# Layer norms three and four without mean: centring by a matrix, the variance as one sum of squares

## The chip, the core and the metric

The kernel runs on one core of one Trainium2 chip. The metric is device time in microseconds, the median of the runs; lower is better. Five engines work side by side, each in its own order, and wait for each other on semaphores: TensorE (PE in the profile) multiplies matrices, VectorE (DVE) and ScalarE (ACT) work element by element, GpSimd (POOL) too, SyncE (SP) issues the transfers.

## What is computed

The reference takes x (16 batches, 512 nodes, 128 features) through four blocks, each followed by a layer norm without gain or offset:

```python
def _layernorm(x, axis=-1, eps=1e-05):
    m = jnp.mean(x, axis=axis, keepdims=True)
    v = jnp.var(x, axis=axis, keepdims=True)
    return (x - m) / jnp.sqrt(v + eps)
...
    x = _layernorm(x + _L2_gnn_ref(x, adj, ...), axis=-1)
    x = _layernorm(x + _L3_gnn_ref(x, ..., adj, ...), axis=-1)
```

The third block (`_L2_gnn_ref`) is a graph convolution that ends in a batch norm over all batches and nodes. The fourth (`_L3_gnn_ref`) is attention over 256 edges: projections of each edge's two ends, a leaky ReLU, a softmax per source node, a weighted sum, and last a product `Y @ W_out.T`. This case is about the third and the fourth layer norm.

## The kernel before

X stays in SBUF as 128 partitions (nodes of a chunk) by 4 chunks (C), 16 batches (NB) and 128 features (D). The program has four phases; the last, `phase_attention` (861 to 995 us), holds both norms. Its work is a list `order` of items (kind, number), written by `first_part`, `slot(k)` for k from 0 to 17, and `drain`. Each engine walks the same list and does the items that are its own, so the list sets each engine's order. A slot k works on several batches at different depths: T of batch k+5, G of batch k, U of k-1, W of k-2, and for k from 9 on S and P of earlier batches.

The items of one batch n, in the order of its data:

- z: ScalarE applies the batch norm to block three's output (L2320). T: TensorE transposes it, four 128x128 blocks (L2230), and VectorE adds it to X (L2392).
- s3, v3, p3, sh3, ap3, the third norm: VectorE takes the statistics of each of the four chunks (L570), then for a group of one or two batches (`GROUPS3`) five small operations make mean and variance (`variances`, L2402 to L2406); GpSimd raises the variance to the power -0.5 (`roots`, L2500); VectorE makes the shift (L2414); the chunks are scaled and shifted, one to three of the four on VectorE (L2444), the rest on ScalarE (L2348).
- xs, xl: ScalarE rounds X (aXH, L2328), GpSimd makes the rest (aXL, the low part, `low_part`, L78). G: TensorE gathers (L2239). U: projections (L2247, L2250). lr: leaky ReLU on VectorE (L2422). W: scores (L2258). Every four batches a softmax: sc, mx, df on VectorE, ex on ScalarE, at and dn on TensorE (L2266, L2275).
- va, vh, vl: weighted values on GpSimd (L2508), rounded on ScalarE (vah, L2342), low part on GpSimd, for the last four batches on VectorE. S: TensorE scatters (L2284), ScalarE evacuates (aY, L2332). P: the output projection (L2293). R: VectorE adds it to X (L2392).
- s4, v4, p4, sh4, ap4, the fourth norm, as the third, in groups `GROUPS4` of four to one batches; ScalarE does all four chunks of batches 0 to 9, three of 10 to 13, two of 14 and 15, and VectorE the rest. Then SyncE stores the batch.

`own` is a semaphore by which VectorE waits for its own last result (`link`).

Of the kernel before, what the change touches and what calls it, by code (L numbers as in the profile page):

```python
# [6 lines left out]
ALU = mybir.AluOpType  # L7
# [9 lines left out]
P = 128  # L17
# [73 lines left out]
def phase_operators(nc, sh, d):  # L91
# [13 lines left out]
    with ExitStack() as ctx:  # L105
# [105 lines left out]
        def _(pool):  # L211
# [424 lines left out]
def phase_main(nc, sh, d):  # L636
# [6 lines left out]
    with ExitStack() as ctx:  # L643
# [438 lines left out]
        def _(pe):  # L1082
# [922 lines left out]
def phase_attention(nc, sh, d, out):  # L2005
# [8 lines left out]
    with ExitStack() as ctx:  # L2014
# [21 lines left out]
        norms = [(sb(f"n{k}work", [P, 3, NB * C]), sb(f"n{k}scale", [P, NB * C]), sb(f"n{k}shift", [P, NB * C]))  # L2036
                 for k in (3, 4)]
        assert nc.sbuf_base <= sh.outputs_at
        O2, tmp = sh.outputs, sh.A
        norm = sh.norm  # L2040
        names = ("z_done", "pe_dve", "dve_free", "pe_act", "act_free", "sc_mm", "own", "var3", "root3", "shift3",
                 "var4", "root4", "shift4", "x3_dve", "x3_act", "xh_done", "xl_done", "lr_done", "sc_done", "sd_done", "ex_done",
# [6 lines left out]
        def first_part():  # L2049

            return [("z", 0), ("z", 1), ("T", 0), ("z", 2), ("s3", 0), ("v3", 0), ("p3", 0), ("T", 1), ("z", 3), ("s3", 1),
                    ("sh3", 0), ("ap3", 0), ("v3", 1), ("p3", 1), ("T", 2), ("busy", 0), ("z", 4), ("xs", 0), ("xl", 0), ("s3", 2),
                    ("sh3", 1), ("ap3", 1), ("v3", 2), ("p3", 2), ("xs", 1), ("xl", 1), ("T", 3), ("s3", 3), ("v3", 3), ("p3", 3)]

        def slot(k):
# [23 lines left out]
            if 0 <= m - 2 < NB:  # L2079
                items += [("s4", m - 2)] + [("v4", i) for i, (b0, b1) in enumerate(GROUPS4) if b1 == m - 1]  # L2080
# [14 lines left out]
            if k == 0:  # L2095
                items += [("sh3", 2), ("ap3", 2), ("xs", 2), ("sh3", 3), ("ap3", 3)]
            else:
                items += [("xs", 3)] * (k == 1) + [("sh3", i) for i in ready] + [("ap3", k + 3)] * (k + 3 < NB)
# [4 lines left out]
            if t < NB:  # L2103
                items += [("s3", t)] + [("v3", i) for i, (b0, b1) in enumerate(GROUPS3) if b1 == t + 1]
# [13 lines left out]
            for i, (b0, b1) in enumerate(GROUPS4):  # L2118
                if b1 == m - 2:
                    items += [("sh4", i)]  # L2120
# [4 lines left out]
        def drain():  # L2125
# [3 lines left out]
            weighted = [("P", 8), ("P", 9), ("s4", 7), ("R", 8), ("sh4", 1), ("ap4", 4), ("vh", 12), ("S", 11), ("R", 9), ("vl", 12),  # L2129
# [4 lines left out]
            last = [("P", 13), ("ap4", 7), ("S", 15), ("s4", 12), ("v4", 4), ("p4", 4), ("R", 13), ("sh4", 3), ("ap4", 8),  # L2134
# [10 lines left out]
        def chunks3(n):  # L2145

            split = C // 2 if n < 3 else C - 1 if 5 < n < 11 else 1
            return range(0, split), range(split, C)

# [12 lines left out]

        dve_ring, act_ring = {}, {}
# [52 lines left out]
        def _(pe):  # L2216
# [100 lines left out]
        def _(act):  # L2317
# [5 lines left out]
            def split_x(n):  # L2323
                if n >= 2:
                    act.wait_ge(S["pe_act"], act_ring["G", n - 2] + 1)
                act.wait_ge(S["x3_dve"], n + 1)
                act.wait_ge(S["x3_act"], n + 1)
# [16 lines left out]
            def apply(n, k, chunks):  # L2344
                act.wait_ge(S[f"shift{k}"], group_of((GROUPS3, GROUPS4)[k - 3], n) + 1)
                for c in chunks:
                    row, i = sh.X[:, c, n, :], C * n + c
                    ins = act.activation(row, row, ACT.Identity, bias=norms[k - 3][2][:, i:i + 1],  # L2348
                                         scale=norms[k - 3][1][:, i:i + 1])
                return ins  # L2350

            for item in order:
# [15 lines left out]
                elif kind == "ap3":  # L2368
                    apply(n, 3, chunks3(n)[1]).then_inc(S["x3_act"], 1)
                elif kind == "ap4":  # L2370
                    apply(n, 4, chunks4(n)[1]).then_inc(S["x4_act"], 1)

        @block.vector
        def _(dve):
# [19 lines left out]
            def row_stats(item):  # L2394
                dve.wait_ge(S["dve_free"], dve_ring[item] + 1)
                return norm.take_stats(dve, item[1])

            def variances(rows, work):

                stats = norm.stats[:, rows, :]  # L2400
                a, b, c = (work[:, k, rows] for k in range(3))
# [192 lines left out]
```

## Time and profile before

| | |
|---|---|
| median of 3 runs | 994.72 us (994.46 to 996.04) |
| the profiled execution | span 994.9 us; no separate time is given for it, it is taken as the span |
| PE busy | 933.1 us (94%) |
| DVE busy | 664.6 us (67%) |
| ACT busy | 546.2 us (55%) |
| POOL busy | 311.3 us (31%) |
| mean granted TensorE clock | 0.983 of full speed |

Busy shares are averages over the span; the phases have different limits. In a timeline an operation's time is its own, from start to end, and the next one in line may start before it ends, so the distance between two starts is what it costs its engine. In brackets stands how long the engine was idle before it, and what ended that.

### The profile page before, as it was taken

Reading aid. Unit: us, or ns where it says so; the run is one execution under the profiler, and the core shown is the slowest. Engines: PE = TensorE matmul, PEld = TensorE weight load, DVE = VectorE, ACT = ScalarE, POOL = GpSimd, SP = SyncE. Lnnn points to the kernel's source line nnn. Section 1 sums busy time; section 2 is a strip of 40 time slices with the busy share of each in tenths; the row PEclk is TensorE's granted clock in tenths of the full one; section 3 lists DMA queues with packets and bytes.
Section 4 is the critical chain, followed back from the end, with each engine's and each line's share of the span. In section 5 each row is a group of like instructions: output and inputs, shape, how many; then the busy total and the mean of one; then the engine's idle time right before and its main releaser. Section 6 shows DMA issues by size and latency. Waiting matters only on the chain. (4 is left out here: it accounts for less than half of the span.)

```text
span 994.9 us, 14572 instructions
## 1 busy us (share of the span) xinstructions
PE 933.1 (94%) x5202; PEld 801.6 (81%) x5202; DVE 664.6 (67%) x1628; ACT 546.2 (55%) x1136; POOL 311.3 (31%) x289
## 2 busy tenths in 40 slices
PE   7999998999999999999999999899989999978993
PEld 5689987899998898998889899788778974556773
DVE  7665444445647657665755775598887877788867
ACT  2042314764636565554656564557677648475667
POOL 3011222331233234223323333224333230155663
PEclk9999999999999999999999999999999999999998
DMA  8040011001010100101010010301010000000014
GB/s 227 2 82 22 2 43 64 22 22 43 1 44 1 43 22 1 43 2 43 1 43 22 3 42 1 125 1 56 14 39 22 1 1 1 0 1 1 1 43 127
DMA packets 33994, 31.62 MB, mean 32 GB/s; under 512 B 8450, under 2 KB 28034, under 8 KB 33924
## 3 DMA queue, kind: packets, MB, share of 16 engines
q1 hardware_dynamic: 32900, 30.64, 10.0%
q8 instruction: 41, 0.67, 0.3%
q14 instruction: 29, 0.24, 0.1%
q10 hardware_dynamic: 960, 0.07, 0.1%
q0 software_dynamic: 64, 0.00, 0.0%
HBM read 22.83 MB, written 7.87 MB: 31 GB/s over the span
## 5 line engine op out<-in xcount | busy, mean ns | idle before, releaser
L1368 ACT ACTIVATE gates<-psum,gbias 128x256 f32<-128x256 f32 (+2 forms) x312 | 159.2, 565 | 70.5 <-PE psum L67 66.1
L65 PE MATMUL psum<-LS,WI 128*128 128x256 f32 (+2 forms) x312 | 104.1, 334 | 8.8 <-ACT gates L1368 6.2
L78 POOL TENSOR_TENSOR LS<-A,LS 128x512 fp32r<-128x512 f32 (+2 forms) x44 | 48.6, 1105 | 177.5 <-ACT LS L1353 177.4
L67 PE MATMUL psum<-LS,WI 128*128 128x256 f32 (+2 forms) x312 | 102.9, 330 | 0.0
L66 PE MATMUL psum<-LS,WI 128*128 128x256 f32 (+2 forms) x312 | 102.9, 330 | 0.0
L78 POOL TENSOR_TENSOR LS<-Hodd,LS 128x512 fp32r<-128x512 f32 (+2 forms) x44 | 48.3, 1097 | 153.2 <-ACT LS L1353 153.2
L78 DVE TENSOR_TENSOR yl<-psum,yh 128x512 fp32r<-128x512 f32 x58 | 39.6, 689 | 65.5 <-ACT yh L1310 43.9
L78 POOL TENSOR_TENSOR XSl<-X,XSh 128x512 fp32r<-128x512 f32 x32 | 43.0, 1344 | 107.0 <-ACT XSh L1305 107.0
L65 PE MATMUL psum<-B2h,LT2h 128*128 128x256 f32 x256 | 72.7, 284 | 1.0 <-DVE X L1481 1.0
L65 PEld LDWEIGHTS psum<-LS,WI 128*128 128x128 f32 x312 | 59.2, 190 | 17.4 <-POOL LS L78 10.2
L67 PE MATMUL psum<-B2h,LT2l 128*128 128x256 f32 x256 | 72.4, 283 | 0.0
L66 PE MATMUL psum<-B2l,LT2h 128*128 128x256 f32 x256 | 72.4, 283 | 0.0
L1375 ACT ACTIVATE tc<-cell 128x512 f32<-128x512 f32 (+2 forms) x88 | 45.2, 514 | 48.1 <-DVE cell L1664 26.9
L66 PEld LDWEIGHTS psum<-LS,WI 128*128 128x128 f32 x312 | 59.3, 190 | 5.0
L67 PEld LDWEIGHTS psum<-LS,WI 128*128 128x128 f32 x312 | 59.4, 190 | 4.2
L65 PE MATMUL psum<-LS,WH 128*128 128x256 f32 (+2 forms) x192 | 60.1, 313 | 0.0
L66 PE MATMUL psum<-LS,WH 128*128 128x256 f32 (+2 forms) x192 | 59.9, 312 | 0.0
L67 PE MATMUL psum<-LS,WH 128*128 128x256 f32 (+2 forms) x192 | 59.8, 312 | 0.0
L65 PE MATMUL psum<-Eh,yh 128*128 128x384 f32 x168 | 56.6, 337 | 0.0
L67 PE MATMUL psum<-Eh,yl 128*128 128x384 f32 x168 | 56.3, 335 | 0.0
L66 PE MATMUL psum<-El,yh 128*128 128x384 f32 x168 | 56.2, 335 | 0.0
L570 DVE BATCH_NORM_STATS2 nstats<-X 128x6 f32<-128x128 f32 x256 | 54.9, 278 | 0.5
(379 smaller groups left out, 2699.8 us busy)
## 6 DMA issues: line engine op xcount, KB each, us to landing
WI<-lstm_weights SPq DMA_DIRECT2D x14, 512.0 KB, 3.6
WH<-lstm_weights SPq DMA_DIRECT2D x11, 512.0 KB, 4.6
X<-in_x SPq DMA_DIRECT2D x16, 256.0 KB
out<-X SPq DMA_DIRECT2D x16, 256.0 KB, 2.3
lstm_weights<-WI SPq DMA_DIRECT2D x4, 512.0 KB, 3.2
lstm_weights<-WH SPq DMA_DIRECT2D x3, 512.0 KB, 2.7
A<-in_adj SPq DMA_DIRECT2D x4, 256.0 KB, 4.4
z_A<-in_adj SPq DMA_DIRECT2D x1, 1024.0 KB, 5.3
```

Of the source, the lines that this page charges most:

```text
L65: pe.matmul(out, lhs[0], rhs[0], start=start, stop=False)
L66: pe.matmul(out, lhs[0], rhs[1], start=False, stop=False)
L67: return pe.matmul(out, lhs[1], rhs[0], start=False, stop=stop)
L78: return eng.tensor_tensor(out, full, high.bitcast(F32), ALU.subtract)
L570: return dve.bn_stats(self.stats[:, bass.ds(self.sh.C * n + c, 1), :], self.sh.X[:, c, bass.ds(n, 1), :])
L1368: act.activation(gates[:, gate, 0:n], sh.psum[:, gate, 0:n], ACT.Tanh if gate == G else ACT.Sigmoid, bias=gbias[:, p_ - 1, gate:gate + 1]) ...
L1375: act.activation(tcs[:, 0:n], cell[:, s % 2, 0:n], ACT.Tanh).then_inc(S["tanh_done"], 1)
```

## The change

A matrix `centre`, the identity minus 1/128 in every place, is made once on GpSimd. A product with it takes the mean off 128 features. X comes out of the second norm with mean zero, so for the third norm it is enough to centre what is added: T becomes four products with `centre` instead of four transposes. For the fourth norm `centre` is multiplied into the last weight matrix once (item wt). Then the mean is zero, and the variance of a row is the sum of its squares over 128: VectorE does one `tensor_tensor_reduce` per chunk (scale 1/128, start value EPS), which writes the squares to a scratch tile and the sum to n3power or n4power. The five small operations, the shift and their waits are gone. The third norm's scaling moves wholly to VectorE, as one operation of 128x512 with the scale spread over each chunk; ScalarE's scaling of the fourth norm is a copy with a scale and no shift.

```diff
+            pool.wait_ge(S["idn"], 1)
+            pool.tensor_scalar(sh.centre[:, :], sh.ident[:, :], -1.0 / P, None, ALU.add)
...
-                for k in range(3 if i else 2 * J):
+                for k in range(2 if i else 2 * J):
                     ins = pe.transpose(bank(n)[:, k * P:(k + 1) * P], bn["aw" if i else "wn"][:, k, :], sh.ident[:, :])
+                if i:
+                    ins = pe.matmul(bank(n)[:, 2 * P:3 * P], bn["aw"][:, 2, :], sh.centre[:, :], start=True, stop=True)
...
-            return [("z", 0), ("z", 1), ("T", 0), ("z", 2), ("s3", 0), ("v3", 0), ("p3", 0), ("T", 1), ("z", 3), ("s3", 1),
+            return [("z", 0), ("z", 1), ("T", 0), ("z", 2), ("s3", 0), ("p3", 0), ("T", 1), ("z", 3), ("s3", 1),
...
-                    ins = pe.transpose(dve_bank(("T", n))[:, cols], tmp[:, n % QB, cols], sh.ident[:, :])
+                    ins = pe.matmul(dve_bank(("T", n))[:, cols], tmp[:, n % QB, cols], sh.centre[:, :], start=True,
+                                    stop=True)
...
-            def apply(n, k, chunks):
-                act.wait_ge(S[f"shift{k}"], group_of((GROUPS3, GROUPS4)[k - 3], n) + 1)
+            def apply(n, chunks):
+                act.wait_ge(S["root4"], group_of(GROUPS4, n) + 1)
                 for c in chunks:
                     row, i = sh.X[:, c, n, :], C * n + c
-                    ins = act.activation(row, row, ACT.Identity, bias=norms[k - 3][2][:, i:i + 1],
-                                         scale=norms[k - 3][1][:, i:i + 1])
+                    ins = act.activation(row, row, ACT.Copy, scale=norms[1][1][:, i:i + 1])
...
+            def mean_squares(item, k, groups):
+
+                n, used = item[1], squared.index((k, item[1])) % 3
                 dve.wait_ge(S["dve_free"], dve_ring[item] + 1)
-                return norm.take_stats(dve, item[1])
...
+                for c in range(C):
+                    row, i = sh.X[:, c, n, :], C * n + c
+                    ins = dve.tensor_tensor_reduce(squares[:, used, c, :], row, row, 1.0 / D, EPS, ALU.mult, ALU.add,
+                                                   norms[k - 3][0][:, i:i + 1])
+                if any(n + 1 == b1 for _, b1 in groups):
+                    ins.then_inc(S[f"var{k}"], 1)
...
+            def apply(n, k, groups, chunks):
+                dve.wait_ge(S[f"root{k}"], group_of(groups, n) + 1)
+                rows = sh.X[:, chunks.start:chunks.stop, n, :]
+                scale = norms[k - 3][1][:, C * n + chunks.start:C * n + chunks.stop]
+                return dve.tensor_tensor(rows, rows, scale.unsqueeze(2).broadcast_to([P, len(chunks), D]), ALU.mult)
```

VectorE's order in slots 3 and 4, from the first scaling of a group to its end (X is added to from psum at L2392, lr is the leaky ReLU, nstats the statistics). Before:

```order
L2444 TENSOR_SCALAR X<-X,n3scale,n3shift 128x128 x3
L570 BN_STATS nstats<-X 128x6 x4
L2422 SCALAR_TENSOR_TENSOR lr<-aUV 128x256
L2392 TENSOR_TENSOR X<-psum,X 128x4x128
L2444 TENSOR_SCALAR X<-X,n3scale,n3shift 128x128 x3
L570 BN_STATS nstats<-X 128x6 x4
L2402 TENSOR_TENSOR n3work<-nstats 128x8
L2403 SCALAR_TENSOR_TENSOR n3work<-nstats 128x8
L2404 TENSOR_TENSOR n3work<-nstats 128x8
L2405 SCALAR_TENSOR_TENSOR n3work<-n3work 128x8
L2406 SCALAR_TENSOR_TENSOR n3work<-n3work 128x8
```

In the changed kernel, at the same place, from the last chunk of one batch's squares to the first of the next (the two ISA rows are the product and the readout of its sum):

```order
L2394 ISA squares,n3power<-X 128x128
L2394 ISA n3power 128x1
L2404 SCALAR_TENSOR_TENSOR lr<-aUV 128x256
L2386 TENSOR_TENSOR X<-psum,X 128x4x128
L2427 TENSOR_TENSOR X<-X,n3scale 128x4x128
L2394 ISA squares,n3power<-X 128x128
L2394 ISA n3power 128x1
```

Each statistic has become a pair, four pairs a batch, the scalings one operation, and nothing stands behind the second batch's squares.

ScalarE's last items, from batch 14's evacuation on (aY) to the branch. Before:

```order
L2332 ACTIVATE aY<-psum 128x512
L2342 ACTIVATE vah<-va 128x256
L2348 ACTIVATE X<-X,n4shift,n4scale 128x128 x4
L2332 ACTIVATE aY<-psum 128x512
L2348 ACTIVATE X<-X,n4shift,n4scale 128x128 x24
L2014 UNCONDITIONAL_BRANCH
```

And in the changed kernel:

```order
L2329 ACTIVATE aY<-psum 128x512
L2339 ACTIVATE vah<-va 128x256
L2345 ACTIVATE X<-X,n4scale 128x128 x4
L2329 ACTIVATE aY<-psum 128x512
L2345 ACTIVATE X<-X,n4scale 128x128 x24
L2018 UNCONDITIONAL_BRANCH
```

The order and the counts are the same; one operand is gone.

## Rows read from the trace of the kernel before

**Rows 1.** Busy time by stage: length, a column for each engine, granted clock, DMA share, GB/s.
```profile
870.00:880.00 10.00, 7.26 (x37) 5.65 (x38) 9.54 (x43) 6.94 (x14) 4.53 (x5) 1.00 0.00 0
...
940.00:950.00 10.00, 10.00 (x55) 7.56 (x55) 7.52 (x20) 4.99 (x10) 5.50 (x8) 1.00 0.00 1
...
980.00:995.00 15.00, 3.04 (x20) 2.67 (x20) 9.99 (x47) 11.48 (x30) 4.51 (x4) 0.70 0.60 173
```

**Rows 2.** Timeline of VectorE (DVE), six slots: start, us, line, operation, idle before.
```profile
878.99 0.35 DVE L2402 TENSOR_TENSOR n3work<-nstats 128x8 f32<-128x8 f32 x1
...
886.07 1.26 DVE L2402 TENSOR_TENSOR n3work<-nstats 128x8 f32<-128x8 f32 x1
...
889.75 1.26 DVE L2414 SCALAR_TENSOR_TENSOR n3shift<-n3work,n3scale 128x8 f32<-128x8 f32 x1 [0.93 <-POOL n3scale L2500]
891.05 0.86 DVE L2444 TENSOR_SCALAR X<-X,n3scale,n3shift 128x128 f32<-128x128 f32 x3
891.82 0.86 DVE L570 BATCH_NORM_STATS2 nstats<-X 128x6 f32<-128x128 f32 x4
892.60 0.41 DVE L2422 SCALAR_TENSOR_TENSOR lr<-aUV 128x256 f32<-128x256 f32 x1
892.93 0.68 DVE L2392 TENSOR_TENSOR X<-psum,X 128x512 f32<-128x512 f32 x1
893.53 1.69 DVE L2444 TENSOR_SCALAR X<-X,n3scale,n3shift 128x128 f32<-128x128 f32 x3
...
896.03 0.17 DVE L2402 TENSOR_TENSOR n3work<-nstats 128x8 f32<-128x8 f32 x1
896.12 0.17 DVE L2403 SCALAR_TENSOR_TENSOR n3work<-nstats 128x8 f32<-128x8 f32 x1
...
896.40 0.17 DVE L2405 SCALAR_TENSOR_TENSOR n3work<-n3work 128x8 f32<-128x8 f32 x1
896.61 0.17 DVE L2406 SCALAR_TENSOR_TENSOR n3work<-n3work 128x8 f32<-128x8 f32 x1
...
907.38 0.17 DVE L2402 TENSOR_TENSOR n3work<-nstats 128x8 f32<-128x8 f32 x1
```

**Rows 3.** Timeline of GpSimd (POOL), two of these slots.
```profile
886.00 1.30 POOL L78 TENSOR_TENSOR aXL<-X,aXH 128x512 fp32r<-128x512 f32 x1 [3.11 <-ACT aXH L2328]
887.97 1.75 POOL L2500 TENSOR_TENSOR n3scale<-n3work,const 128x8 f32<-128x8 f32 x1 [0.67 <-DVE n3work L2406]
```

**Rows 4.** Timeline of TensorE (PE): one slot, a transpose group, a projection.
```profile
886.95 0.60 PE L2230 MATMUL psum<-ident,A 128*128 128x128 f32 x4
...
890.84 0.60 PE L2230 MATMUL psum<-ident,A 128*128 128x128 f32 x4
891.28 0.60 PE L2247 MATMUL psum<-aZ,z_aWT 128*128 128x256 f32 x2
...
925.25 1.16 PE L2293 MATMUL psum<-z_aWT,aY 128*128 128x128 f32 x8
926.17 0.48 PE L2239 MATMUL psum<-z_GZ,aXH 128*128 128x512 f32 x1
```

**Rows 5.** Groups by line and form, 858 to 995 us: busy us, mean ns.
```profile
L2320 ACT ACTIVATE A<-O,bsh,bsc 128x512 f32<-128x512 f32 x16 | 12.4, 801 | 9.9 <-PEq L1864 9.9
...
L2328 ACT ACTIVATE aXH<-X 128x512 fp32r<-128x512 f32 x16 | 9.9, 621 | 0.2
```

**Rows 6.** Timeline of ACT, the end.
```profile
982.26 9.43 ACT L2348 ACTIVATE X<-X,n4shift,n4scale 128x128 f32<-128x128 f32 x24
```

**Rows 7.** Granted TensorE clock (last but two columns) in stretches of 1 us.
```profile
863.00:864.00 1.00, 0.97 (x5) 0.52 0.00 0
...
911.00:912.00 1.00, 1.00 (x4) 0.50 0.00 0
```

**Rows 8.** Timeline of ScalarE (ACT), batch 0 of the fourth norm.
```profile
955.70 1.65 ACT L2348 ACTIVATE X<-X,n4shift,n4scale 128x128 f32<-128x128 f32 x4 [1.64 <-DVE n4shift L2414]
957.25 0.41 ACT L2342 ACTIVATE vah<-va 128x256 fp32r<-128x256 f32 x1
```

More of the change, by code:

```diff
@@ L2035, in phase_attention @@
         val = sb("val", [P, QB, K, D], F32R)
-        norms = [(sb(f"n{k}work", [P, 3, NB * C]), sb(f"n{k}scale", [P, NB * C]), sb(f"n{k}shift", [P, NB * C]))
-                 for k in (3, 4)]
+        norms = [(sb(f"n{k}power", [P, NB * C]), sb(f"n{k}scale", [P, NB * C])) for k in (3, 4)]
+        squares = sb("squares", [P, 3, C, D])
         assert nc.sbuf_base <= sh.outputs_at
         O2, tmp = sh.outputs, sh.A
-        norm = sh.norm
-        names = ("z_done", "pe_dve", "dve_free", "pe_act", "act_free", "sc_mm", "own", "var3", "root3", "shift3",
-                 "var4", "root4", "shift4", "x3_dve", "x3_act", "xh_done", "xl_done", "lr_done", "sc_done", "sd_done", "ex_done",
+        names = ("z_done", "pe_dve", "dve_free", "pe_act", "act_free", "sc_mm", "own", "var3", "root3",
+                 "var4", "root4", "x3_done", "xh_done", "xl_done", "lr_done", "sc_done", "sd_done", "ex_done",
                  "soft", "va_done", "va_hi", "va_lo", "x4_dve", "x4_act", "stored")
@@ L2103, in slot @@
             if t < NB:
-                items += [("s3", t)] + [("v3", i) for i, (b0, b1) in enumerate(GROUPS3) if b1 == t + 1]
+                items += [("s3", t)]
             if 0 <= m < NB:
@@ L2161, in low_on_dve @@
             return n >= NB - QB
+        squared = [(int(item_[0][1]), item_[1]) for item_ in order if item_[0] in ("s3", "s4")]
         dve_ring, act_ring = {}, {}
@@ L2392, in added @@
                 dve.tensor_tensor(x, by_chunk(dve_bank(item)), x, ALU.add).then_inc(S["dve_free"], 1)
-            def row_stats(item):
+            def mean_squares(item, k, groups):
+                n, used = item[1], squared.index((k, item[1])) % 3
                 dve.wait_ge(S["dve_free"], dve_ring[item] + 1)
-                return norm.take_stats(dve, item[1])
-            def variances(rows, work):
-                stats = norm.stats[:, rows, :]
-                a, b, c = (work[:, k, rows] for k in range(3))
-                dve.tensor_tensor(b, stats[:, :, 1], stats[:, :, 4], ALU.subtract)
-                dve.scalar_tensor_tensor(c, stats[:, :, 2], D * EPS, stats[:, :, 5], ALU.add, ALU.add)
-                link(dve.tensor_tensor(a, stats[:, :, 1], stats[:, :, 4], ALU.add))
-                link(dve.scalar_tensor_tensor(b, b, 0.25, b, ALU.mult, ALU.mult))
-                return dve.scalar_tensor_tensor(b, c, 1.0 / D, b, ALU.mult, ALU.add)
-            def rows_of(groups, g):
-                return slice(C * groups[g][0], C * groups[g][1])
-            def shifts(k, g, rows):
-                work, scale, shift = norms[k - 3]
-                dve.wait_ge(S[f"root{k}"], g + 1)
-                dve.scalar_tensor_tensor(shift[:, rows], work[:, 0, rows], -0.5, scale[:, rows], ALU.mult, ALU.mult)\
-                    .then_inc(S[f"shift{k}"], 1)
+                for c in range(C):
[4 more added lines that the diff above has]
+                    ins.then_inc(S[f"var{k}"], 1)
             def leaky(n):
@@ L2439, in attention @@
                     .then_inc(S["dve_free"], 1)
-            def apply(n, k, chunks):
-                for c in chunks:
-                    row, i = sh.X[:, c, n, :], C * n + c
-                    ins = dve.tensor_scalar(row, row, norms[k - 3][1][:, i:i + 1], norms[k - 3][2][:, i:i + 1],
-                                            ALU.mult, ALU.add)
-                return ins
+            def apply(n, k, groups, chunks):
[3 more added lines that the diff above has]
+                return dve.tensor_tensor(rows, rows, scale.unsqueeze(2).broadcast_to([P, len(chunks), D]), ALU.mult)
             for item in order:
@@ L2496, in roots @@
             def roots(k, groups, g):
-                work, scale, _ = norms[k - 3]
+                power, scale = norms[k - 3]
                 rows = slice(C * groups[g][0], C * groups[g][1])
                 pool.wait_ge(S[f"var{k}"], g + 1)
-                pool.tensor_tensor(scale[:, rows], work[:, 1, rows], sh.const[:, sh.ROOT, 0:rows.stop - rows.start],
+                pool.tensor_tensor(scale[:, rows], power[:, rows], sh.const[:, sh.ROOT, 0:rows.stop - rows.start],
                                    ALU.pow).then_inc(S[f"root{k}"], 1)
```

52 lines of the change are left out of this document (17 added, 35 removed), and 7 rows, old and new, of tables (last, weighted).

## The prediction, made before the changed kernel ran

> **What bounds it now.** I read the stages by windows first, then the chain that ended last, then each engine's timeline over the last phase (861 to 995 us of a 994.9 us span). Everything before 861 us is untouched except for one small operation on GpSimd early on, where it waits, and one transpose that becomes a product; both cost nothing I can see. In the last phase the bound changes three times [rows 1]: to about 926 us VectorE is full (9.54 of 10 us) and TensorE waits; from 926 to 955 TensorE is full and VectorE waits; at the end ScalarE runs 24 scalings in a row and VectorE is two thirds busy beside it. The chain of waits follows these three in the same order.
>
> The VectorE stage repeats every two slots (one group of two batches). The pair from 886.07 to 896.03 us takes 9.96 us [rows 2]. Three things in it matter. First, the group's root on GpSimd takes 1.75 us [rows 3] and VectorE idles 0.93 us for it. Second, VectorE operations with two SBUF inputs, and the scalings, stand still while GpSimd streams a low part: L2402 needs 0.17 us at 896.03 and 1.26 us at 886.07, where GpSimd began a low part 0.07 us earlier; the shift (L2414) behind the root takes 1.26 us too, as GpSimd starts the next low part when the root ends [rows 2, 3], and three scalings at 893.53 take 1.69 instead of 0.86. Third, the statistics are not hit by this: four take 0.86 us wherever they stand.
>
> **What the change costs and gives, per piece.**
>
> *Sum of squares.* Each statistic becomes two VectorE instructions, a 128x128 product with two SBUF inputs and a readout of one column. Neither is in the trace. Four statistics hold VectorE 0.78 us (891.82 to 892.60), so 0.195 us from start to start. The two-input operation at L2422 holds it 0.33 us for 256 columns (892.60 to 892.93) [rows 2], 0.13 more for twice the columns, so I price the product as a statistic, 0.195. The readout lies between two rows: short operations in line start 0.09 us after each other (896.03, 896.12), short ones that wait for the one before start 0.21 us apart (896.40, 896.61) [rows 2]. If the readout queues, a block costs 0.28 us; if it waits for the product's end and the next product for it, 0.31 + 0.21 = 0.52 (L2422's 0.42 is 0.09 over its hold; a product so is 0.28, and 0.03 for the signal). I take 0.28, since nothing in the program waits between the two. Four blocks: 1.1 us for 0.78 (0.34 more); the upper end, 2.1.
>
> The Trainium skill (VectorE: DVE Perf Modes, Two Vector instructions with no wait between them) lists an accumulator output as two instructions, each held only when a start quadrant changes; all start in the first here, so by it the low end holds.
>
> *Variance and shift.* The five small operations take 0.75 us per group from 896.03, 17 times, and a shift each. Gone. But the shift also stood in the stall behind the root, and the scaling, now the first to need the root, will stand there instead. So only the 0.75 and the rows' own 0.1 are saved, 0.85 per group.
>
> *Scaling of norm three.* VectorE did 1, 2 or 3 chunks at 0.26 each (three from 891.05 to 891.82); now one 128x512 operation with two SBUF inputs, 0.6 us (L2392, 892.93 to 893.53) [rows 2]. Near zero on average (27 chunks were 7.0 us, 14 batches are 8.4). ScalarE loses 35 scalings, which it had idle time for.
>
> *Transpose as product.* Four transposes hold TensorE 0.44 us (890.84 to 891.28), four products of the same size 0.92 (925.25 to 926.17), since each fp32 product is two records [rows 4]: +0.48 us for each of 16 batches, at half clock double. In the VectorE-bound slots it fits just: from transpose to transpose without idle time is 3.89 us (886.95 to 890.84) [rows 4], so 4.37 now, 8.7 a pair.
>
> *Scaling of norm four.* ScalarE loses the shift operand. With two operands 128x512 takes 801 ns, with none 621 [rows 5]: 90 ns an operand. So 24 scalings at the end, 9.43 us [rows 6], lose 24 x 0.09 = 2.2 us, if scales and output keep up.
>
> **The sum, by stage.**
> - 861 to 880: TensorE's clock is at the 1.2 GHz level around 863 to 866 us [rows 7], so the first three groups cost near 1.8 us where they cost 0.9, 2.7 in all, of which VectorE's adds and squares cover about 1.1; five batches of squares add 1.7. Against these 3.3, four variances leave VectorE, 4 x 0.75 = 3.0. +0.3.
> - 880 to 915, pair by pair: root and its latency 1.9 (0.93 of work under it), stall behind it 1.3, scaling 0.6, squares 1.1, leaky 0.33, add 0.6, second stall 0 to 1.3 (0.8 taken), scaling 0.6, squares 1.1: 8.3 us, so TensorE's 8.7 sets the pace. Before, from L2402 to L2402: 7.1, 9.96, and 11.35 with the softmax in it [rows 2]. The first loses 1.6; the second gains 1.2; the third, with VectorE as its bound, changes by 0.2 at most. The pair after 907.38 had TensorE at 1.2 GHz near 911 us [rows 7]; there the variance's 0.75 may come through. 1.6 - 1.2 - 0.7 = -0.3.
> - 915 to 931: TensorE is full, three batches add 3 x 0.48 = +1.4.
> - 931 to 955: TensorE-bound with no transposes; the extra VectorE work has 1 to 2 us of idle per slot as cover. 0. Without that cover it would be 0.34 per slot, 1.7.
> - 955 to 967: four scalings stand on ScalarE ahead of each vah, 1.55 us (955.70 to 957.25) [rows 8], and the next low part and product wait for vah. Three such cycles x 4 x 0.09 = -1.1.
> - 967 to 982: the shift and four scalings ahead of vah go (-0.7); VectorE's squares then meet GpSimd's weighted values and give part back. -0.4.
> - End: -2.2, as worked out above.
>
> 0.3 - 0.3 + 1.4 - 1.1 - 0.4 - 2.2 = -2.3 us: 994.9 - 2.3 = 992.6 of span; the runs' median lies 0.2 under this profile's span, so **992.4 us**. 0.2% (2.0 us) is about what a measurement here can tell from no change.
>
> **Rivals.**
> 1. *The readout waits (slower).* Fourteen batches' squares lie on the path (11 in norm three, one ahead of a softmax's denominators, two before the last low parts), 56 blocks, so 2.3 / 56 = 0.04 us more per block, 0.32 instead of 0.28, and the gain is gone. At 0.39 (the readout waits, the next product doesn't) it is 56 x 0.11 = +6.2, 998.6 us; at 0.52, 56 x 0.24 = +13.4, 1005.8. For it: a sum ends only with the last element. Against: nothing in the program waits there. Chance 0.22.
> 2. *The product runs at half rate (slower).* If a second fp32 input beside a sum costs half the rate, a 128-column product takes as long as L2422 for 256 columns, 0.42 us [rows 2], 0.13 more than a 128-column operation: 56 x 0.13 = +7.3, 999.7 us. L2422 has both inputs fp32 in SBUF and gains a column per cycle like L2392 (0.27 us more for 256 more), so without a sum there is no half rate here. Chance 0.06.
>    The Trainium skill (Vector Engine (DVE) Microarchitecture Reference, Points that are easy to get wrong) says that this two-input family halves its throughput with two SBUF sources other than bf16, since no port is left for the accumulator. L2422 is of that family, and the trace disagrees where no sum is kept; with one no row shows it.
> 3. *More stalls.* The squares are two-input operations where the statistics were immune. I counted one and a half low parts per pair; if the weighted values and their low parts on GpSimd (from 913 us on) meet squares too, and all of it lands on the path, +2 to +4: 994.4 to 996.4. Chance 0.18.
> 4. *The end is not ScalarE's.* Output takes 173 GB/s over the last 15 us [rows 1] and VectorE is two thirds busy there; if stores or VectorE's squares pace the end, the 2.2 us shrink to 0.5: 994.1. Chance 0.13.
> 5. *More is gained.* If TensorE no longer idles ahead of 911 us, the 3.7 us at 1.2 GHz go and give 1.8; with the three late products hidden too (1.4), 989.2. Chance 0.09.
>
> **Numbers.** Forecast 0.32, its own range 990.5 to 994 (each of the six terms may be off by 0.5 to 1). Rivals in order 0.22, 0.06, 0.18, 0.13, 0.09. Faster than 992.7 are rival 5 (0.09), seven tenths of the forecast (0.23) and, where two pieces offset, parts of 3 and 4 (0.08): 0.40. Slower than 996.7 are rivals 1 and 2, less a readout only a little late (0.25), and the top of rival 3 (0.04): 0.29. Same 0.31. The range leaves out the upper half of rival 1 and little below: 989 to 1000.
>
> **What would show it.** Readouts starting 0.2 us after their product and products 0.09 after those, right; readouts after the product's end, rival 1. A product of 0.41 us: rival 2. Scalings of norm four on ScalarE 390 ns alone and 0.30 between starts. Products of T 0.92 us a group. Stalls of 1.3 us inside squares where low parts run: rival 3. G of batches 1 to 8 starting within 1 us of before; G of batch 11 about 1.5 later; the first of the last 24 scalings near 982; the last store issued 2 us earlier. The forecast fails first by the price of a block, since 56 of them lie on the path.

## The result and the profile after

The changed kernel took 988.3 us (median of 4 runs, 987.63 to 988.91) against 995.38 before, a ratio of 0.9928 with a 95% interval of [0.9915, 0.9942]: 7.1 us faster. The forecast was 992.4 us, with a range down to 989.0. The direction was right, the size too small, and the time lies just below the range.

To see where the time went I measure from the phase's first z (ScalarE's L2320, now L2318) to fixed points: the start of the four reciprocals that end the softmaxes (inverse, on VectorE), the start of the last low part on VectorE, and the end of the span. The first z starts at 861.45 us before and at 859.17 after; the 2.28 us ahead of it are not the change's work (e1, e2 and e10 below). Within the phase it is 133.45 us before and 127.03 after, 6.4 us less:

| stretch, up to | before | after | difference | forecast |
|---|---|---|---|---|
| first reciprocal | 51.38 | 48.43 | -2.95 | 0.0 |
| second reciprocal | 20.45 | 19.95 | -0.5 | +1.4 |
| third reciprocal | 21.72 | 22.40 | +0.7 | 0.0 |
| fourth reciprocal | 12.02 | 11.60 | -0.4 | -1.1 |
| last low part | 13.03 | 11.70 | -1.3 | -0.4 |
| end | 14.85 | 12.95 | -1.9 | -2.2 |
| sum | 133.45 | 127.03 | -6.4 | -2.3 |

The forecast's stages (861 to 915, 915 to 931, 931 to 955, 955 to 967, 967 to 982 us, end) stand beside the stretch that each of them fills. From the third reciprocal on the forecast came out in total: -3.7 us, measured -3.7. The miss lies ahead of it: +1.4 forecast, -2.8 measured.

First the block of squares. VectorE's timeline of the changed kernel, in the slot that answers to [rows 2] (start, us, engine, line, operation):

```profile
886.62 1.77 DVE L2427 TENSOR_TENSOR X<-X,n3scale 128x512 f32<-128x512 f32 x1
888.31 0.28 DVE L2394 CUSTOM_DVE_ANT_0 squares<-X 128x128 f32<-128x128 f32 x1
888.52 0.08 DVE L2394 DVE_READ_ACCUMULATOR2_ANT n3power<- 128x1 f32 x1
888.52 0.28 DVE L2394 CUSTOM_DVE_ANT_0 squares<-X 128x128 f32<-128x128 f32 x1
888.73 0.08 DVE L2394 DVE_READ_ACCUMULATOR2_ANT n3power<- 128x1 f32 x1
888.73 0.28 DVE L2394 CUSTOM_DVE_ANT_0 squares<-X 128x128 f32<-128x128 f32 x1
...
889.16 0.41 DVE L2404 SCALAR_TENSOR_TENSOR lr<-aUV 128x256 f32<-128x256 f32 x1
890.20 0.69 DVE L2386 TENSOR_TENSOR X<-psum,X 128x512 f32<-128x512 f32 x1 [0.62 <-PE psum L2227]
890.80 1.53 DVE L2427 TENSOR_TENSOR X<-X,n3scale 128x512 f32<-128x512 f32 x1
```

Products start every 0.21 us, and a readout starts at the same instant as the next product. Four blocks take 0.85 us (888.31 to 889.16), where statistics took 0.78 and I had priced 1.1. The readout neither waits nor queues, and the product shows no half rate: it is 0.28 us long, where rival 2 had 0.41. Rivals 1 and 2 are dead. The Trainium skill (Vector Engine (DVE) Microarchitecture Reference, Points that are easy to get wrong) says that the scalar-tensor-tensor family halves its throughput with two SBUF sources other than bf16. The leaky ReLU is of that family, with two fp32 sources in SBUF, and the trace disagrees: 128 columns of a product, 256 of the leaky ReLU and 512 of the addition, which has only one source in SBUF, take 0.28, 0.41 and 0.69 us, 0.13 or 0.14 for each 128 more. Whether the product, which the profile calls CUSTOM_DVE_ANT_0, belongs to the family no row says. The Trainium skill (VectorE: DVE Perf Modes, Two Vector instructions with no wait between them) has an accumulator output as two instructions that are held only when a start quadrant changes; the trace agrees, as none of them was held.

In the last row but one VectorE waits 0.62 us for TensorE. From the phase's start to the first reciprocal it waits 7.2 us ahead of this addition, where it was 2.1 before. The windows of the changed kernel that answer to [rows 1] (length, busy time of PE, PEld, DVE, ACT, POOL, granted clock, DMA share, GB/s):

```profile
880.00:890.00 10.00, 7.97 (x45) 6.06 (x45) 8.73 (x32) 4.92 (x9) 5.01 (x4) 1.00 0.00 0
890.00:900.00 10.00, 10.00 (x58) 7.73 (x56) 8.66 (x26) 6.11 (x10) 5.08 (x4) 1.00 0.01 2
900.00:910.00 10.00, 10.00 (x60) 7.92 (x58) 9.01 (x29) 4.47 (x9) 5.10 (x6) 1.00 0.00 1
910.00:920.00 10.00, 10.00 (x55) 7.91 (x54) 8.02 (x23) 6.29 (x13) 8.50 (x11) 1.00 0.01 2
```

TensorE is full from 890 us on, as the forecast said for these pairs (8.7 us each): G of batches 3 to 7 starts at 882.79, 887.15, 891.50, 895.86 and 900.22 us, 4.36 us apart. Its timeline shows T as priced, 0.90 us a group (889.10 to 890.00; 0.44 for the transposes of [rows 4]):

```profile
889.10 1.06 PE L2227 MATMUL psum<-centre,A 128*128 128x128 f32 x8
890.00 0.60 PE L2245 MATMUL psum<-aZ,z_aWT 128*128 128x256 f32 x2
```

Around the first softmax VectorE is the bound. Three operations of its timeline, first before, then after (sco opens the softmax, exT is what TensorE's denominators wait for):

```profile
901.81 0.41 DVE L2471 TENSOR_TENSOR sco<-psum,lg 16x256 f32<-16x256 f32 x1
908.98 0.18 DVE L2431 COPY exT<-psum 128x32 f32<-128x32 f32 x1
912.83 0.34 DVE L2435 RECIPROCAL inverse<-psum 128x32 f32<-128x32 f32 x1
```

```profile
897.92 0.41 DVE L2445 TENSOR_TENSOR sco<-psum,lg 16x256 f32<-16x256 f32 x1
904.36 0.19 DVE L2413 COPY exT<-psum 128x32 f32<-128x32 f32 x1 [0.25 <-PE psum L2264]
907.60 0.35 DVE L2417 RECIPROCAL inverse<-psum 128x32 f32<-128x32 f32 x1
```

Less the 2.28 us of head start, sco comes 1.6 us earlier, exT 2.3 and the reciprocal 2.95. Most of the 0.73 us between sco and exT is the five small operations (907.38 to 908.04 us before, 0.66). The 0.6 behind exT have two parts: before, shift and three scalings took VectorE 2.06 us (909.99 to 912.05), the one scaling takes 1.70 (905.05 to 906.75); and VectorE gets the root 0.69 us behind exT's start, where it was 1.01.

The end, in ScalarE's timeline, answers to [rows 6]: 7.10 us for the 24 scalings instead of 9.43, 0.295 from start to start, 388 ns each where 90 ns less than before was forecast.

```profile
975.45 7.10 ACT L2345 ACTIVATE X<-X,n4scale 128x128 f32<-128x128 f32 x24
```

### The profile page after: what moved, and what is told of

Its sections match the earlier page's. It is cut to its first block and busy times, and to the rows that moved or that the text cites. A ratio compares the mean times of both kernels' runs of the same rounds, so it can differ in the third digit from the quotient of the medians.

```text
span 986.2 us, 14674 instructions
## 1 busy us (share of the span) xinstructions
PE 935.8 (95%) x5267; PEld 806.7 (82%) x5267; DVE 656.3 (67%) x1639; ACT 528.3 (54%) x1101; POOL 314.4 (32%) x290
## 5 line engine op out<-in xcount | busy, mean ns | idle before, releaser
L65 PEld LDWEIGHTS psum<-B2h,LT2h 128*128 128x128 f32 x256 | 49.0, 192 | 1.7 <-DVE X L1485 1.2
```

The costliest lines, as they stand in the source:

```text
L65: pe.matmul(out, lhs[0], rhs[0], start=start, stop=False)
```

## The experiments

There are twelve runs, two of them of kernels already seen, each against the kernel before on the same chip. Times are medians; ratios are to before, with 95% intervals. Medians of different runs can come from different chips, so differences within the phase stand beside them.

**e1, the kernel before once more; e2, the matrices alone.**

> The kernel before, unchanged, profiled a second time. In its first profile TensorE ran at the 1.2 GHz level from about 12.7 to 16.7 us, in that of the changed kernel it did not, and everything after stands 2.3 us earlier there. If that stretch comes and goes from run to run, some executions here have a span near 992.6 us and some near 994.9, or this profile has none; if it belongs to the kernel before, all spans are near 994.9 and the stretch is there again.

> The kernel before with the matrix centre in SBUF, its operation on GpSimd and the product that makes the last weights, nothing else. Theory 'chance': the 2.3 us ahead of 861 us have nothing to do with the change, time as before within 1 us (ratio 0.999 to 1.001). Rival 'placement': the new operation or the shifted addresses cause them, then every execution is 2.3 us faster (ratio 0.9977) and TensorE is at full clock from 12 to 17 us.

```diff
+        sh.centre = sb("centre", [P, P])
...
+            pool.tensor_scalar(sh.centre[:, :], sh.ident[:, :], -1.0 / P, None, ALU.add)
...
+                    ins = pe.matmul(bank(n)[:, 2 * P:3 * P], bn["aw"][:, 2, :], sh.centre[:, :], start=True, stop=True)
```

e1: 995.5 us, ratio 0.9992 [0.9983, 1.0001]; e2: 995.38 us, 0.9991 [0.9979, 1.0002]. The matrices are worth nothing measurable, and 'placement' is out. Over all runs, executions of the unchanged kernel took 991.1 to 998.0 us, with mean granted clocks of 0.992 to 0.982. Windows of the kernel before's first profile, of its second, and of the changed kernel show part of why: stretches at the 1.2 GHz level come and go.

```profile
12.00:16.00 4.00, 3.63 (x11) 2.40 (x11) 3.43 (x7) 1.99 (x5) 1.60 (x8) 0.64 1.15 295
908.00:912.00 4.00, 3.39 (x16) 2.52 (x17) 3.13 (x8) 1.18 (x3) 3.02 (x2) 0.85 0.00 0
912.00:916.00 4.00, 4.00 (x18) 2.98 (x17) 3.50 (x12) 1.61 (x4) 1.60 (x3) 0.72 0.00 0
```

```profile
12.00:16.00 4.00, 3.60 (x8) 2.48 (x9) 3.75 (x7) 1.68 (x4) 1.41 (x8) 0.66 1.20 292
908.00:912.00 4.00, 3.49 (x19) 2.61 (x20) 3.13 (x9) 1.09 (x3) 3.02 (x2) 1.00 0.02 4
912.00:916.00 4.00, 3.74 (x21) 2.77 (x20) 3.86 (x19) 1.71 (x4) 1.61 (x3) 1.00 0.00 0
```

```profile
12.00:16.00 4.00, 3.99 (x18) 2.86 (x17) 4.00 (x9) 1.36 (x3) 1.48 (x9) 1.00 1.17 308
912.00:916.00 4.00, 4.00 (x24) 2.99 (x23) 2.45 (x3) 2.41 (x5) 4.00 (x6) 1.00 0.02 4
```

In the second profile of before the clock is full from 908 to 916 us, and yet the second reciprocal comes 71.66 us after the first z, against 71.83 with the slow stretch: the stretch near 911 us cost 0.2. That takes the ground from rival 5, which gave it 1.8 us.

The head start of 2.28 us is the luck of an execution, not of the change. Over all profiles the first z starts at 859.2 to 861.5 us in the kernel before and its variants and at 859.0 to 860.7 in the changed kernel and its variants. The stretch at 12 us is in both profiles of before and in those of e2, e4 and e5, not in the others, but it isn't the whole cause. e10, the changed kernel again, has no such stretch in its granted clock, and yet its first z starts at 860.58, 1.4 us later than in the first profile. Its products there start 0.43 us apart at first, where those of the first profile start 0.23 apart (13.22, 13.45):

```profile
12.00:16.00 4.00, 4.00 (x13) 3.21 (x13) 4.00 (x9) 1.02 (x3) 1.63 (x9) 1.00 1.20 294
13.98 0.63 PE L442 MATMUL psum<-LT0h,Ll 128*128 128x512 f32 x1
14.41 0.63 PE L444 MATMUL psum<-LT0l,Lh 128*128 128x512 f32 x1
```

A third stretch, at 861 us, does bear on the change. It is in both profiles of before and both of the changed kernel, but not in those of e2 and e11. Up to the first reciprocal e2 differs from the kernel before only in the matrix and one product early on, and e11 from the changed kernel in nothing. Without it the kernel before needs 51.41 us to the first reciprocal (e2), with it 51.38. The changed kernel needs 46.79 (e11) and 48.43: its first 24 product records of T take 1.63 us longer in the stretch. First the changed kernel, then e11:

```profile
860.03 4.57 PE L2227 MATMUL psum<-centre,A 128*128 128x128 f32 x24 [1.80 <-ACT A L2318]
```

```profile
859.82 2.94 PE L2227 MATMUL psum<-centre,A 128*128 128x128 f32 x24 [1.80 <-ACT A L2318]
```

So the change gives 6.4 us within the phase where this stretch falls, and by these two profiles 8.1 where it doesn't (133.47 in e2, 125.34 in e11).

I also compare at equal mean clock. At 0.987 and 0.988, 37 executions of before average 993.1 us of span, and 8 of the changed kernel (e10's among them) 987.0: 6.1 us, which fits the 6.4 within the phase.

**e9, the third norm's shift alone.** This one settles the miss.

> The kernel before without the shift of the third norm alone: no L2414, the scalings take the scale only and wait for the root. The mean is then not taken off in the third norm. Statistics, small operations, transposes and the fourth norm are as before. The prediction said that the shift gives only its own 0.1 us, as the scaling then stands in the stall behind the root instead: within 0.7 us of before. Theory 'shift': the stall of 1.26 us held up the shift and then three scalings behind it; scalings that run into the stall themselves and ScalarE's that start at the root's end lose less, about 1 us a pair in three pairs ahead of the first softmax's reciprocal, which then starts near 48.5 us after the first z and not 51.4; 2 to 3.5 us faster.

```diff
-                elif kind == "sh3":
-                    shifts(3, n, rows_of(GROUPS3, n))
...
+                    if k == 3:
+                        ins = dve.tensor_scalar(row, row, norms[0][1][:, i:i + 1], None, ALU.mult)
```

(ScalarE's scalings of this norm lose the shift operand too, and both engines wait for the root instead.) 990.49 us, ratio 0.9951 [0.9936, 0.9966]: 4.7 us faster with everything else as before, more than either theory gave. VectorE's timeline in the slot of [rows 2]:

```profile
884.97 0.68 DVE L2395 TENSOR_TENSOR X<-psum,X 128x512 f32<-128x512 f32 x1
886.59 1.71 DVE L2448 TENSOR_SCALAR X<-X,n3scale 128x128 f32<-128x128 f32 x3 [0.93 <-POOL n3scale L2504]
888.22 0.86 DVE L570 BATCH_NORM_STATS2 nstats<-X 128x6 f32<-128x128 f32 x4
```

From the root's end to the next statistics VectorE needs 1.63 us; with the shift it was 2.07 (889.75 to 891.82 [rows 2]). The stall is still there, but only the first scaling stands in it; before, the shift stood in it, and then came three scalings. The rest is on ScalarE. What the trace of the kernel before answers when asked about the shift's line (for the third norm 10 shifts of 150 to 1258 ns, for the fourth 7):

```profile
who waited for it (us, times):
  ACT X L2348: 18.4, 10
```

ScalarE sat 18.4 us, in ten waits over both norms, until a shift was there, 14.8 of them in eight waits of the third norm; without it its scalings start when the root ends. How the gain divides between the two engines no run separates. From the first z to the first reciprocal e9 takes 46.79 us, 4.6 less than before, and from there on the distance grows to 6.0 us at the second reciprocal and stays near 5.4. (Its profile had no slow stretch of the clock at 861 us, as before's had; but e2's had none either, and it took 51.41. At a mean clock of 0.988 three executions of e9 average 988.2 us of span against 992.7 of before, 4.5 less.)

**e5, statistics and small operations back.**

> The changed kernel, but each variance again from four statistics and the five small operations (0.75 us a group), with their waits; no shift. The result is the same. In the changed kernel the first softmax's reciprocal starts 48.4 us after the phase's first z, in two profiles of the kernel before 51.4. Theory 'small operations': the gain ahead of it is the small operations on VectorE's way to the root, so they bring it back to 50.5 to 51.5 and the time to 990.5 to 991.5 us. Rival 'shift': the gain is the shift and the stall it stood in, which stays away here: 49 or less, time within 1 us of 988.3. As I had priced the squares (0.28 us a block for 0.195) the statistics would even give 0.34 us a batch back and the time would fall to 986 to 988.

```diff
-                for c in range(C):
-                    row, i = sh.X[:, c, n, :], C * n + c
-                    ins = dve.tensor_tensor_reduce(squares[:, used, c, :], row, row, 1.0 / D, EPS, ALU.mult, ALU.add,
-                                                   norms[k - 3][0][:, i:i + 1])
+                ins = sh.norm.take_stats(dve, n)
+                for b0, b1 in groups:
+                    if n + 1 == b1:
+                        link(ins)
+                        variances(slice(C * b0, C * b1), k).then_inc(S[f"var{k}"], 1)
```

993.12 us, ratio 0.9986 [0.9974, 0.9998]: 4.8 us above the changed kernel, more than expected; 4.2 within the phase, and 3.6 of span at mean clocks of 0.987 and 0.988. The first reciprocal comes after 49.82 us, 1.4 later than in the changed kernel (half of what the small operations were to explain; the shift explains the rest), the last stretches are 1.0 and 1.7 longer. The 1.0 is not all the edit's: this profile has a stretch at the 1.2 GHz level from 964.7 to 968.1 us, which the changed kernel's has not. The 1.7 at the end was a surprise, since ScalarE's cheap scalings are in this kernel. Its timeline:

```profile
979.41 5.06 ACT L2346 ACTIVATE X<-X,n4scale 128x128 f32<-128x128 f32 x17
984.72 2.39 ACT L2346 ACTIVATE X<-X,n4scale 128x128 f32<-128x128 f32 x7 [0.25 <-POOL n4scale L2477]
```

ScalarE now waits for a root. Each group's small operations delay it: the root of batches 13 and 14 starts 5.84 us after the last low part (983.05 and 977.21), in the changed kernel 4.50 (977.75 and 973.25).

**e4, the shift operand back on ScalarE.**

> The changed kernel with ScalarE's scaling of the fourth norm given a shift operand again, a column of zeros; the result is the same. As predicted: 90 ns for each of the 24 last scalings (2.2 us), 1.1 in the three cycles behind 955 us and part of 0.4: 3.5 us, 991.8 us. Rival 'the end is not ScalarE's': stores or VectorE pace the end, 989 to 989.8 us.

```diff
-                    ins = act.activation(row, row, ACT.Copy, scale=norms[1][1][:, i:i + 1])
+                    ins = act.activation(row, row, ACT.Identity, bias=nothing[:, 0:1],
+                                         scale=norms[1][1][:, i:i + 1])
```

990.48 us, ratio 0.9937 [0.9924, 0.9950]: +2.2 us by the medians and 2.1 within the phase (the ratios alone would give 0.9), between the forecast's 3.5 and the rival's 0.7 to 1.5. The 24 scalings take 9.33 us again:

```profile
977.11 9.33 ACT L2346 ACTIVATE X<-X,nothing,n4scale 128x128 f32<-128x128 f32 x24
```

The end is 1.65 us longer than in the changed kernel, the two stretches ahead of it 0.3 and 0.2. So of the forecast's 1.1 for the cycles behind 955 us only 0.2 belongs to the operand. Together with e5: either edit alone leaves the end at 14.6 to 14.7 us, where it was 14.85; only both bring it to 12.95. The two gains at the end must not be added to each other.

**e3 and e7, T from both sides.**

> The changed kernel with T as four transposes again; the mean is then not taken off what is added for the third norm, all else is done. Theory 'as predicted': the products cost 1.4 us between 915 and 931 us, so 986.9 us. Theory 'hidden': VectorE's saved work made the gain and the products are covered by it, 988.3 within 0.7. Theory 'clock': the products keep TensorE busy and so its clock up; with transposes the stretch at 1.2 GHz near 911 us comes back and the time is 990 or more.

> The kernel before with the two centring products (T and the last weights) and nothing else of the change; statistics, shifts and scalings are all as before, and the result is the same. As predicted T's product costs 0.48 us for 16 batches where TensorE is full or at 1.2 GHz: +0.3 and +1.4, 997.2 us against 995.5. Rival 'clock': a busier TensorE keeps its clock and the time is within 0.7 us of before. Rival 'gain from T': the first softmax's reciprocal comes before 50 us after the first z, which would say that T and not VectorE moved it.

```diff
-                    ins = pe.matmul(dve_bank(("T", n))[:, cols], tmp[:, n % QB, cols], sh.centre[:, :], start=True,
-                                    stop=True)
+                    ins = pe.transpose(dve_bank(("T", n))[:, cols], tmp[:, n % QB, cols], sh.ident[:, :])
```

(The diff is e3's, on the changed kernel; e7 has the opposite one, with e2's, on the kernel before.) e3: 988.23 us, ratio 0.9917 [0.9902, 0.9933], the changed kernel's median. e7: 997.29 us, ratio 1.0023 [1.0009, 1.0037], +2.2 us, where +1.7 was forecast. Within the phase, e3 is 1.0 us ahead of the changed kernel at the first reciprocal and at the two behind it, then loses 2.1 us before the last low part; e7 is 1.1 us behind at the first, 2.8 at the second and 3.5 at the third. So the product costs at least 1.0 us in this program (e3's profile has a slow stretch of the clock at 882 us that the changed kernel's has not), ahead of the first reciprocal, where TensorE sets the pace of the pairs, and nothing between 915 and 931 us, where the forecast put its 1.4. In the kernel before it cost 3.5 within the phase (of that profile; its slow stretch of the clock from 908 to 916 us was the longest seen there, granted 0.54 and 0.61). That e3's median is not lower goes with what it loses late and with its clock: 0.981 to 0.987 in its six executions, 0.986 and more in ten of the changed kernel. The late loss falls together with a stretch at the 1.2 GHz level from 960 to 967 us (e6 below). 'Clock' is not confirmed as it was put: a slow stretch did come, at 882 us and not at 911, but e3 was still a microsecond ahead behind it.

**e6, the scaling of norm three split as before.**

> The changed kernel with the third norm's scaling split as before: one to three chunks on VectorE as one operation, the rest on ScalarE as copies with a scale. The result is the same. As predicted the move to VectorE is worth nothing: 988.3 within 0.5. Rival 'stall': on VectorE the scaling stands still while GpSimd streams (1.09 us on average for 0.68), so with less of it there the time falls by 1 us or more. Rival 'latency': ScalarE starts its chunks late and the rounding of X waits for them: 1 us or more slower.

```diff
-                    apply(n, 3, GROUPS3, range(0, C)).then_inc(S["x3_done"], 1)
+                    apply(n, 3, GROUPS3, chunks3(n)[0]).then_inc(S["x3_done"], 1)
...
+                elif kind == "ap3":
+                    apply(n, chunks3(n)[1], 3).then_inc(S["x3_act"], 1)
```

987.2 us, ratio 0.9929 [0.9905, 0.9954]. The first reciprocal comes 1.6 us earlier than in the changed kernel (46.82 us after the first z). That part of the change, which the forecast put near zero, costs 1.6 us there, as 'stall' said. From the second reciprocal on the lead is 1.2 us. 2.4 us are lost again up to the last low part, so the median hides it. That loss is not the split's: e12 has the split too and takes 11.61 and 11.67 us for the two stretches in which e6 takes 12.26 and 13.43. What e6's profile has there, like e3's, is TensorE at 1.2 GHz. First e6, then e12:

```profile
960.00:967.00 7.00, 7.00 (x30) 6.61 (x31) 3.88 (x20) 2.84 (x11) 4.38 (x6) 0.51 0.27 77
```

```profile
960.00:967.00 7.00, 6.17 (x44) 5.63 (x45) 4.68 (x29) 3.85 (x13) 4.92 (x7) 1.00 0.25 75
```

Three of e6's six executions have a mean clock of 0.989 and spans of 983.2 to 983.9 us, the other three 0.983 to 0.985 and 986.9 to 989.8.

**e8, the squares twice.**

> The changed kernel with each sum of squares done twice, the second to a tile of its own; the result is the same. A batch then costs VectorE 0.85 us more. If 56 blocks lie on the path, as I had counted, the time rises by 56 x 0.213 = 12 us, 1000 us. If VectorE has 1.0 us of idle time in the pairs ahead of the softmaxes and 1 to 2 us a slot behind 926 us, as the profile after shows, only the batches beside the softmaxes and the last ones count (about 16 blocks beside softmaxes 0 and 1, 8 ahead of the last low parts, some at the end): 5 to 7 us, 993.5 to 995.5.

```diff
+                    dve.tensor_tensor_reduce(again[0][:, used, c, :], row, row, 1.0 / D, EPS, ALU.mult, ALU.add,
+                                             again[1][:, k - 3, i:i + 1])
```

1011.56 us, ratio 1.0164 [1.0141, 1.0187]: +23 us, far above both expectations. 128 more blocks are 27 us of VectorE, and nearly all of it lands. Two rows show why the 56 blocks that I counted were no bound:

```profile
887.27 1.34 DVE L2397 CUSTOM_DVE_ANT_0 squares<-X 128x128 f32<-128x128 f32 x1
...
895.87 0.69 DVE L2387 TENSOR_TENSOR X<-psum,X 128x512 f32<-128x512 f32 x1 [3.25 <-PE psum L2228]
```

```profile
890.00:900.00 10.00, 10.00 (x42) 7.90 (x41) 6.01 (x37) 3.09 (x6) 3.03 (x2) 0.72 0.00 0
```

Longer squares run into GpSimd's streams (1.34 us for 0.28), TensorE idles behind them (busy 4.40 of 10 us from 880 to 890), falls to 1.2 GHz (granted 0.72 in the window above) and then keeps VectorE waiting 3.25 us. Of each added block 0.18 us lands (23.3 over 128). If a waiting readout landed in the same share on the 128 blocks of the changed kernel, an estimate, rival 1 would have cost 12 or 26 us and not the 6 or 13 that I gave it.

**e10 to e12, the changed kernel again and two that go further.**

> The changed kernel, unchanged, once more. Its profile took 11.7 us from the last softmax's reciprocal to the last low part on VectorE, where the profiles of the kernels with transposes and with split scalings took 13.8 and 13.4 and the kernel before 13.0. If 11.7 belongs to the kernel, it is there again within 0.3; if it is chance in how GpSimd's streams fall, it comes out anywhere from 11.7 to 13.5. Time 988.3 within 1.

> The changed kernel with two chunks instead of one of batches 10 to 13 scaled on VectorE in the fourth norm. The result is the same. ScalarE's last 24 scalings become 20: if ScalarE alone paces the end, 4 x 0.295 = 1.2 us less, 987.1. If VectorE, which gets 4 chunks (0.8 us) ahead of its last scaling, or the stores pace it, within 0.4 of the changed kernel.

> The changed kernel with the third norm's scaling split between VectorE and ScalarE as before the change, and two chunks of batches 10 to 15 on VectorE in the fourth. The result is the same. The split gave 1.1 us in the median and some 2.5 at equal granted clock, the last scalings should give 1.2: 985 to 986 us. If the split's gain is lost again in the stretch behind the last softmax, as its profile showed, 986.5 to 988.

```diff
-            split = 0 if n < 10 else 1 if n < NB - 2 else C // 2
+            split = 0 if n < 10 else C // 2
```

(The diff is e11's; e12 has it and e6's.) e10: 989.19 us, ratio 0.9925 [0.9901, 0.9949]; the late stretch is 11.67 us again, so it belongs to the program. e11: 987.73 us, ratio 0.9926 [0.9908, 0.9944]. Its profile has 20 scalings at the end, 5.94 us instead of 7.10, and still 12.94 us from the last low part to the end; its last scaling ends 4.8 us ahead of the end of the span, the changed kernel's 3.7. The stores fill that time. The transfers' activity in 12 us up to just behind the end, first the changed kernel (975 to 987 us), then e11 (973 to 985; 40 slices each, busy tenths and GB/s):

```profile
DMA  0899100009982998999999999999999999300000
GB/s 0 253 285 287 50 0 0 0 26 292 294 253 65 295 292 224 295 285 266 301 285 285 294 271 302 270 292 294 272 282 300 280 295 288 96 0 0 0 0 0
```

```profile
DMA  0499500006993899999799999999999999800000
GB/s 0 143 295 288 147 0 0 0 0 207 294 288 86 242 268 297 292 285 270 195 273 314 282 256 317 283 254 326 280 253 317 289 285 295 236 9 0 0 0 0
```

Both move mostly 250 to 300 GB/s, without a pause, over the last 21 full slices (6.3 us). The fourth norm's end has passed from ScalarE to the stores. That no other engine paces it is argued from these rows, not tested by a run. e12: 986.34 us, ratio 0.9904 [0.9886, 0.9922], the fastest median of all, 2 to 3 us under the changed kernel's two medians, with intervals that overlap. Within the phase it is 1.2 us under the changed kernel: it keeps the split's lead, and its late stretch is 11.67 us, not e6's 13.43.

## Why the prediction fell short

**The shift of the third norm: the step that failed.** "The scaling, now the first to need the root, will stand there instead. So only the 0.75 and the rows' own 0.1 are saved, 0.85 per group." e9 shows 4.7 us for the shift alone. The sentence is right about the stall and wrong about what stood behind it: a scaling that stands in the stall does its work there, whereas the shift had brought 0.1 us of its own and put scalings behind it on two engines. So the shift was worth 4.7 us in the kernel before, not 0.1. In the changed kernel no run brings it back alone; but e5, which has the statistics and small operations back and not the shift, has its first reciprocal 1.6 us ahead of before (49.82 against 51.38), in spite of the product of T and the moved scaling. I counted VectorE's instructions and did not ask who waited for the shift; the trace of before would have answered.

**The softmax pair.** "The third, with VectorE as its bound, changes by 0.2 at most" missed for the same reason. From G of batch 3 to G of batch 8 it was 25.14 us before (884.99 to 910.13) and 22.92 after (882.79 to 905.71). The pairs paced by TensorE came out at the forecast 8.7.

**T's three late products, +1.4.** Nothing of it showed between 915 and 931 us; TensorE's cost was 1.0 or more and lay ahead of 908 us (e3). The size per group was right (0.90 us).

**The block of squares.** 0.213 us, not 0.28. At 56 blocks that is 3.8 us of VectorE that the forecast charged too much, much of it inside pairs that TensorE paces. The long operation on VectorE for norm three, priced near zero, took 1.6 back at the first reciprocal and 1.2 from the second on (e6).

**Behind 955 us** the sum was right, -3.7, by luck, as its terms were not: the cycles gave 0.4 for 1.1, the stretch ahead of the last low part 1.3 for 0.4 (up to 1.0 of it is the fourth norm's small operations, by e5), the end 1.9 for 2.2. The condition "if scales and output keep up" held only because the small operations went too (e4, e5).

**The base.** I took the span of 994.9 us as the time and placed the forecast by the median of 994.72. Runs are 1.8 to 2.5 us above their spans, and that profile was an execution with mean clock 0.983, where more than half had 0.987 or 0.988. What this shifts in the forecast's level is the 0.7 us to the median of 995.38 that the result was compared with, not its difference.

**Rivals.** 1 and 2 fell with the readouts. 3 (more stalls) exists in rows, squares of 0.83 and 1.38 us at 909.94 and 916.33 us, and did not decide. 4 was wrong for this change and describes the next one (e11). 5 named the right sign and the wrong cause (e1).

**Open.** Why TensorE falls to 1.2 GHz at 960 us in e3 and e6 and not in the changed kernel, e11 and e12 isn't shown, nor why the third stretch takes 21.7 us in the kernel before and e2, 24.0 in e8 and 22.4 in all others. The parts add up to about the whole (-4.5 for the shift at equal clock, +1.0 for T, +1.6 for the moved scaling, -4.2 for statistics and small operations within the phase: -6.1 against -6.1 to -6.4). That is weak support: they were taken out of different programs, the last two would be 1.2 and 3.6 by the other measures above, and e4's 2.1 for the operand stands outside the sum, because the end's share hangs on e4's part and e5's together.

## What to carry to other kernels

Before pricing a small instruction at its own length, ask the trace who waits for it: one that stands right behind a wait for another engine, and ahead of work on two, costs what it delays. Gains at a place where several chains end together don't add; take each one out alone before crediting it. And profile both kernels twice before explaining a stretch: here neither the 2.3 us ahead of the phase nor the slow stretch of the clock at 911 us was the change's doing, and the one at 861 us hid 1.6 us of the gain.

## What the runs showed of the hardware

- A sum kept beside a product costs VectorE 0.02 us more than a statistic of the same block: the readout (0.07 to 0.08 us) runs under the next product.
- VectorE's squares stand still while GpSimd streams, up to 1.38 us (916.33 us), where statistics did not (in the kernel before eight take 1.64 us from 877.32 us, 0.2 from start to start, across a low part from 878.05 to 879.32). The single-input scaling of e9 stalled as well (1.71 us for three). The Trainium skill (SBUF — State Buffer, SBUF: two separate sides) has the shared port pair taken by GpSimd or by a VectorE operation that has two SBUF inputs or runs in a 2-port perf mode, the loser blocked whole; the trace agrees in direction.
- Stretches of TensorE at the 1.2 GHz level appear at 12, 861 and 911 us in some executions and not in others of one and the same kernel; spans of the kernel before ran from 989.0 to 996.1 us, with mean clock 0.992 to 0.982. What a stretch costs depends on what is the bound there: at 861 us 1.6 us in the changed kernel and nothing in the kernel before (51.38 us with it, 51.41 without), at 911 us 0.2, at 960 to 967 us 2.4 in e6 against e12.
- The granted clock can read full while products run at half pace: in e10 0.43 us from start to start at 13.98 us, 0.23 in the first profile, both at 1.00.
